# The end of a first stage: a different split of heads, a fused residual, and rows turned group by group

### What does this kernel compute?

```python
def _L0_attn_ref(x, Wv, Wo, Wg, Wb):            # x: (4, 1024, 128), 16 heads of 8
    ...
    def step(S, inp):
        rk_t, wk_t, v_t, g_t, b_t = inp
        pred = jnp.einsum('bhk,bhkd->bhd', wk_t, S)
        err = (v_t - pred) * b_t[..., None]
        S = S + wk_t[..., None] * err[..., None, :]
        o = jnp.einsum('bhk,bhkd->bhd', rk_t, S) * g_t[..., None]
        return (S, o)
    ...
    return out @ Wo.T

x = x + _layernorm(_L0_attn_ref(_layernorm(x), ...))
x = x + _layernorm(_L0_ffn_ref(_layernorm(x), ...))
```

### Which lines change?

VectorE takes 12 heads of the outputs and GpSimd 4; the scan and the steps before keep 11 and 5. The residual is written as y = x + v * rstd in one operation per row block, without the mean of v. A second norm does not see a constant added to a row, so y goes into it as it is, and ScalarE adds -mean * rstd on its own to make x1, which it writes to V and from where it is stored. The second normalising pass signals after each four row blocks, and TensorE turns each group as it is signalled. ScalarE copies a turned group into XA with two operations of 64 partitions x 512 columns in place of eight of 64 x 128.

```diff
+    NDO = 12
+    NQO, KDO, SDO = H - NDO, NDO * DK, NDO * DK * DK
...
         def outputs_dve(dve, step):
-            s0 = ZP[:, 0:SD].rearrange("p (h j k) -> p h j k", h=ND, k=DK)
-            step(dve.tensor_copy(s0, S0[:, 0:ND]))
+            s0 = ZP[:, 0:SDO].rearrange("p (h j k) -> p h j k", h=NDO, k=DK)
+            step(dve.tensor_copy(s0, S0[:, 0:NDO]))
...
-                step(dve.tensor_tensor(x, s0, ph.unsqueeze(2).broadcast_to([P, ND, DK, DK]), ALU.mult))
+                step(dve.tensor_tensor(x, s0, ph.unsqueeze(2).broadcast_to([P, NDO, DK, DK]), ALU.mult))
...
         def outputs_pool(pool, step):
...
-                step(pool.tensor_tensor(x, ph.unsqueeze(2).broadcast_to([P, NQ, DK, DK]), S0[:, ND:H], ALU.mult))
+                step(pool.tensor_tensor(x, ph.unsqueeze(2).broadcast_to([P, NQO, DK, DK]), S0[:, NDO:H], ALU.mult))
...
             sp.wait_ge(x1_ready, 1)
-            sp.dma_start(x1_dram.rearrange("b (c i) d -> (b c) i d", i=L), X[:, :, :]).then_inc(x1_out, 16)
+            sp.dma_start(x1_dram.rearrange("b (c i) d -> (b c) i d", i=L), V[:, :, :]).then_inc(x1_out, 16)
...
         def _(pe):
-            pe.wait_ge(xn1_ready, 1)
             for g in range(NG):
+                pe.wait_ge(xn1_ready, g + 1)
                 if g >= 2:
                     pe.wait_ge(xa_ready, g - 1)
                 turn(xn, g, g)
...
         def _(act):
+            for g in range(NG):
+                act.wait_ge(y_ready, g + 1)
+                for q in range(4 * g, 4 * g + 4):
+                    ins = act.activation(V[:, q, :], X[:, q, :], ACT.Identity, bias=nmr[:, q:q + 1])
+            ins.then_inc(x1_ready, 1)
             for g in range(NG):
                 act.wait_ge(turned, 2 * NG + g + 1)
                 x = PT[g % 2][:, :].rearrange("p (u b c) -> p u b c", u=4, b=B)
                 for a in range(2):
                     r = slice(HALF * a, HALF * a + HALF)
-                    for u in range(4):
-                        s = 4 * g + u + a
-                        ins = act.copy(XA[r, :, s:s + (NC - 1) * L + 1:L], x[r, u])
+                    xa = XA[r, :, a:a + T].rearrange("p b (c l) -> p l b c", l=L)
+                    ins = act.copy(xa[:, 4 * g:4 * g + 4], x[r])
                 ins.then_inc(xa_ready, 1)
...
         def _(dve):
             dve.wait_ge(ph_dve, L + 1)
+            dve.wait_ge(ph_pool, L + 1)
             outputs_dve(dve, run)
...
-            norm_apply(dve, step, nb, vs, vs)
-            step(dve.tensor_tensor(flat(X), flat(X), flat(V), ALU.add))
-            dve.sem_inc(x1_ready, 1)
+            norm_rstd(dve, step, nb)
+            step(dve.scalar_tensor_tensor(nmr[:, :], nb.mv[:, :, 0], -1.0, nb.rstd[:, :], ALU.mult, ALU.mult))
+            for g in range(NG):
+                for q in range(4 * g, 4 * g + 4):
+                    ins = dve.scalar_tensor_tensor(X[:, q, :], V[:, q, :], nb.rstd[:, q:q + 1], X[:, q, :], ALU.mult, ALU.add)
+                step(ins)
+                dve.sem_inc(y_ready, 1)
             norm_stats(dve, step, nb, xs, range(L))
-            norm_apply(dve, step, nb, xs, xns)
-            dve.sem_inc(xn1_ready, 1)
+            norm_rstd(dve, step, nb)
+            for g in range(NG):
+                for q in range(4 * g, 4 * g + 4):
+                    ins = dve.tensor_scalar(xn[:, q, :], X[:, q, :], nb.mv[:, q, 0:1], nb.rstd[:, q:q + 1], ALU.subtract, ALU.mult)
+                ins.then_inc(xn1_ready, 1)
```

More of the change, by code:

```diff
@@ L60, in norm_stats, with norm_rstd @@
     step(ins)
+def norm_rstd(dve, step, nb):
+    for q in range(nb.n):
+        ins = dve.bn_aggr(nb.mv[:, q, :], nb.st[:, q, :])
+    step(ins)
+    step(dve.tensor_copy(nb.var[:, :], nb.mv[:, :, 1]))
+    rsqrt_on_dve(dve, step, nb.var[:, :], nb.rstd[:, :], nb.bits[:, :], nb.half[:, :], bias=LN_EPS)
 def norm_apply(dve, step, nb, src, dst, lo=0, n=None):
@@ L97, in stage_a @@
     BANK = 512
-    assert H == 16 and 2 * SD <= 3 * BANK and 3 * KD <= BANK
+    NDO = 12
+    NQO, KDO, SDO = H - NDO, NDO * DK, NDO * DK * DK
+    assert H == 16 and SDO <= 2 * BANK and 4 * KDO <= BANK and 2 * SD <= 3 * BANK and 3 * KD <= BANK
     with ExitStack() as ctx:
@@ L111, in stage_a @@
         PH = sb("PH", [P, L + 1, 2, D])
-        tmp = sb("tmp", [P, 2 * SD])
+        tmp = sb("tmp", [P, 2 * max(SD, SDO)])
         Zq = sb("Zq", [P, NQ, DK, HZ])
@@ L136, in stage_a @@
         nb = NormBuffers(sb, L)
+        nmr = sb("nmr", [P, L])
         PT = [pb("PT0"), pb("PT1")]
@@ L152, in stage_a @@
             sem("a_xT_ready"), sem("a_projected"), sem("a_v_ready"), sem("a_gb_ready"))
+        y_ready = sem("a_y_ready")
         bv_ready, z_ready, scanned, o_dve, o_pool, x1_ready, xn1_ready, xa_ready = (
@@ L164, in read_dve @@
             z = ZP[:, 0:2 * SD].rearrange("p (h c k) -> p h c k", h=ND, k=DK)
-            t = tmp[:, :].rearrange("p (h c k) -> p h c k", h=ND, k=DK)
+            t = tmp[:, 0:2 * SD].rearrange("p (h c k) -> p h c k", h=ND, k=DK)
             step(dve.tensor_tensor(t, z, keys(R, i, 0, ND).unsqueeze(2).broadcast_to([P, ND, HZ, DK]), ALU.mult))
@@ L180, in step_dve @@
             z = ZP[:, 0:2 * SD].rearrange("p (h a n) -> p h a n", h=ND, a=2)
-            step(dve.tensor_tensor(z, z, tmp[:, :].rearrange("p (h a n) -> p h a n", h=ND, a=2)[:, :, ::-1, :], ALU.add))
+            step(dve.tensor_tensor(z, z, tmp[:, 0:2 * SD].rearrange("p (h a n) -> p h a n", h=ND, a=2)[:, :, ::-1, :], ALU.add))
         def read_pool(pool, step, i):
@@ L204, in outputs_dve @@
         def outputs_dve(dve, step):
-            s0 = ZP[:, 0:SD].rearrange("p (h j k) -> p h j k", h=ND, k=DK)
-            step(dve.tensor_copy(s0, S0[:, 0:ND]))
-            o4 = ZP[:, 2 * BANK:2 * BANK + 4 * KD].rearrange("p (u n) -> p u n", u=4)
+            s0 = ZP[:, 0:SDO].rearrange("p (h j k) -> p h j k", h=NDO, k=DK)
+            step(dve.tensor_copy(s0, S0[:, 0:NDO]))
+            o4 = ZP[:, 2 * BANK:2 * BANK + 4 * KDO].rearrange("p (u n) -> p u n", u=4)
             for u in range(L):
-                x = tmp[:, (u % 2) * SD:(u % 2 + 1) * SD].rearrange("p (h j k) -> p h j k", h=ND, k=DK)
-                ph = PH[:, u + 1, 1, 0:KD].rearrange("p (h k) -> p h k", k=DK)
-                step(dve.tensor_tensor(x, s0, ph.unsqueeze(2).broadcast_to([P, ND, DK, DK]), ALU.mult))
+                x = tmp[:, (u % 2) * SDO:(u % 2 + 1) * SDO].rearrange("p (h j k) -> p h j k", h=NDO, k=DK)
+                ph = PH[:, u + 1, 1, 0:KDO].rearrange("p (h k) -> p h k", k=DK)
+                step(dve.tensor_tensor(x, s0, ph.unsqueeze(2).broadcast_to([P, NDO, DK, DK]), ALU.mult))
                 step(dve.tensor_reduce(o4[:, u % 4, :].rearrange("p (h j) -> p h j", j=DK), x, AX.X, ALU.add))
                 if u % 4 == 3:
-                    step(dve.tensor_tensor(o4, o4, PH[:, u - 2:u + 2, 0, 0:KD], ALU.add))
-                    g = GB[:, u - 3:u + 1, 0:ND].unsqueeze(3).broadcast_to([P, 4, ND, DK])
-                    step(dve.tensor_tensor(O[:, u - 3:u + 1, 0:KD].rearrange("p l (h j) -> p l h j", j=DK),
+                    step(dve.tensor_tensor(o4, o4, PH[:, u - 2:u + 2, 0, 0:KDO], ALU.add))
+                    g = GB[:, u - 3:u + 1, 0:NDO].unsqueeze(3).broadcast_to([P, 4, NDO, DK])
+                    step(dve.tensor_tensor(O[:, u - 3:u + 1, 0:KDO].rearrange("p l (h j) -> p l h j", j=DK),
                                            o4.rearrange("p l (h j) -> p l h j", j=DK), g, ALU.mult))
@@ L223, in outputs_pool @@
             for u in range(L):
-                x = tmpq[:, :, :, :].rearrange("p h k c -> p (h k c)")[:, (u % 2) * NQ * DK * DK:(u % 2 + 1) * NQ * DK * DK]\
-                    .rearrange("p (h j k) -> p h j k", h=NQ, k=DK)
-                ph = PH[:, u + 1, 1, KD:D].rearrange("p (h k) -> p h k", k=DK)
-                step(pool.tensor_tensor(x, ph.unsqueeze(2).broadcast_to([P, NQ, DK, DK]), S0[:, ND:H], ALU.mult))
+                x = tmpq[:, :, :, :].rearrange("p h k c -> p (h k c)")[:, (u % 2) * NQO * DK * DK:(u % 2 + 1) * NQO * DK * DK]\
+                    .rearrange("p (h j k) -> p h j k", h=NQO, k=DK)
+                ph = PH[:, u + 1, 1, KDO:D].rearrange("p (h k) -> p h k", k=DK)
+                step(pool.tensor_tensor(x, ph.unsqueeze(2).broadcast_to([P, NQO, DK, DK]), S0[:, NDO:H], ALU.mult))
                 step(pool.tensor_tensor(x[:, :, :, 0:4], x[:, :, :, 0:4], x[:, :, :, 4:8], ALU.add))
                 step(pool.tensor_tensor(x[:, :, :, 0:2], x[:, :, :, 0:2], x[:, :, :, 2:4], ALU.add))
-                out = O[:, u, KD:D].rearrange("p (h j) -> p h j", j=DK)
+                out = O[:, u, KDO:D].rearrange("p (h j) -> p h j", j=DK)
                 step(pool.tensor_tensor(out, x[:, :, :, 0], x[:, :, :, 1], ALU.add))
                 if u % 4 == 3:
-                    o = O[:, u - 3:u + 1, KD:D]
-                    step(pool.tensor_tensor(o, o, PH[:, u - 2:u + 2, 0, KD:D], ALU.add))
+                    o = O[:, u - 3:u + 1, KDO:D]
```

(16 more changed lines are left out.)

### Where does the old version spend its time?

How to read it: one execution, slowest core, us unless ns; L and a number is a source line. 1 busy time by engine, 2 the same in 40 slices (tenths; PEclk the granted TensorE clock), 3 DMA queues, 4 the chain that set the end, 5 groups by cost and what they waited for, 6 DMA issues and landing times. The chain is left out here.

```text
span 4409.3 us, 106150 instructions
## 1 busy us (share of the span) xinstructions
PE 3807.3 (86%) x39573; PEld 2683.4 (61%) x39573; DVE 3625.8 (82%) x8009; ACT 2779.9 (63%) x5650; POOL 2893.4 (66%) x2909
## 2 busy tenths in 40 slices
PE   1002299999999999999999999999999999789998
PEld 1001167774777757776577756777577775567776
DVE  8988499997999889998899989999799986653334
ACT  1000278885888768886688857888588874543334
POOL 4955299983999749995799938999299970000000
PEclk7555599999999999999999999999999998989999
DMA  0010111120111101111111111111111110000000
GB/s 22 0 19 10 60 35 40 40 63 22 40 40 40 60 25 40 40 40 50 35 40 39 38 44 42 38 40 40 48 38 40 40 35 22 1 6 10 10 10 24
DMA packets 77813, 146.40 MB, mean 33 GB/s; under 512 B 24154, under 2 KB 49940, under 8 KB 75412
## 3 DMA queue, kind: packets, MB, share of 16 engines
q1 hardware_dynamic: 77332, 139.97, 10.9%
HBM read 33.44 MB, written 5.77 MB: 9 GB/s over the span
## 5 line engine op out<-in xcount | busy, mean ns | idle before, releaser
L696 POOL TENSOR_TENSOR b_qk<-b_qk,b_m 128x512 f32<-128x512 f32 x768 | 974.4, 1278 | 323.2 <-DVE b_m L1312 309.7
L703 POOL TENSOR_TENSOR b_qk<-b_qk,b_rn 128x512 f32<-128x512 f32 x768 | 776.6, 1042 | 83.3 <-DVE b_rn L1334 76.0
L789 PE MATMUL b_PQ<-b_wqkv,b_xst 128*128 128x512 f32 x1536 | 791.1, 598 | 38.2 <-POOL b_xst L691 23.7
L1309 DVE TENSOR_TENSOR b_qk<-b_PQ,b_tab 128x512 f32<-128x512 f32 x768 | 529.2, 689 | 113.8 <-ACT b_sq L1075 93.2
L1111 ACT COPY b_PTz<-b_PT 64x512 f32<-64x512 f32 x768 | 443.9, 578 | 239.9 <-PE b_PT L831 235.2
L1075 ACT ACTIVATE b_sq<-b_PQ 128x512 f32<-128x512 f32 x768 | 460.2, 599 | 169.9 <-DVE b_ss L1317 112.6
L807 PEld LDWEIGHTS b_PT<-identf,b_qk 128*128 128x128 f32 x3072 | 370.3, 141 | 318.8 <-issue 295.0
L1312 DVE TENSOR_TENSOR b_m<-b_PQ,b_tab 128x512 f32<-128x512 f32 x768 | 523.1, 681 | 0.0
L1317 DVE TENSOR_REDUCE b_ss<-b_sq 128x8 f32<-128x512 f32 x768 | 503.5, 676 | 0.0
L807 PE MATMUL b_PT<-identf,b_qk 128*128 128x128 f32 x3072 | 473.0, 277 | 3.8 <-ACT b_qTz L1083 2.2
L1083 ACT COPY b_qTz<-b_PT 64x512 f32<-64x512 f32 x768 | 441.1, 574 | 16.1 <-PE b_PT L807 11.4
(11 more groups left out here) (274 smaller groups left out, 7235.7 us busy)
## 6 DMA issues: line engine op xcount, KB each, us to landing
b_VS<-b_V SPq DMA_DIRECT2D x192, 384.0 KB, 3.5
b_VS<-b_V SPq DMA_DIRECT2D x192, 128.0 KB, 3.4
b_wqkv<-in_L_ffn_Wqkv_dram SPq DMA_DIRECT2D x6, 1536.0 KB, 8.1
b_tab<-in_rot_dram SPq DMA_DIRECT2D x6, 1024.0 KB, 8.4
d_w<-in_L_ffn_W_dram SPq DMA_DIRECT2D x32, 128.0 KB, 2.1
b_wo<-in_L_ffn_Wo_dram SPq DMA_DIRECT2D x6, 512.0 KB, 4.2
a_X<-in_L_attn_x_dram SPq DMA_DIRECT2D x1, 2048.0 KB, 8.2
x<-a_X SPq DMA_DIRECT2D x1, 2048.0 KB, 6.8
```

What stands on the lines that cost most here:

```text
L696: pool.tensor_tensor(x, x, m2[:, c % 2, :], ALU.add).then_inc(summed, 1)
L703: pool.tensor_tensor(x, x, rn[:, j % 2, 8 * c:8 * c + 8].unsqueeze(2).broadcast_to([P, 8, DH]), ALU.mult)\
L789: pe.matmul(PQ[c % 2][:, :], xst[:, j % 2, :], wqkv[:, c * 512:(c + 1) * 512], start=True, stop=True)\
L1309: dve.tensor_tensor(qk[:, j % 2, c * 512:(c + 1) * 512].rearrange("p (h d) -> p h d", d=DH), src, ctab, ALU.mult)
```

### How fast was the old version?

| what | before |
|---|---|
| median of 3 runs | 4408.89 us |
| profiled execution, its time | 4411.34 us |
| its span in the profile | 4409.3 us |
| GpSimd's last operation of the outputs (L236) ends | 446.92 us |
| last row statistics of V (L59) end | 452.50 us |
| second normalising pass, X into xn (L73) | 482.07 us, for 8.30 us |
| TensorE turns the first group of xn (L311) | 490.48 us |
| last copy into XA (L405) ends | 508.18 us |
| first load of stage B issued (L628) | 508.44 us |
| first matmul of stage B (L789) | 528.89 us |
| granted TensorE clock from 440 to 520 us | 0.50 |

### What happened to the run time?

The kernel needs nearly the same time, 0.34% less.

The changed kernel took 4394.56 us (median of 7 runs, 4387.38 to 4399.12) beside 4408.89 us before (median of 7, 4405.4 to 4412.23). The ratio is 0.9966, with a 95% interval of 0.9954 to 0.9977: faster by 14.3 us at the medians, and by 10 to 20 us over the interval. The profiled execution took 4392.08 us, its span is 4390.1 us.

A forecast was written before the change was run, and what follows sets the result against it. A serial chain ends the stage, and the next stage loads weights only after its last copy, so savings come off one to one. Terms of 5.3, 2.9 and 14.2 us sum to 22.4 of 4408.9 us: 4387 us, range 4379 to 4395.

The forecast's parts named there:

- Level outputs: Outputs, twelve heads on VectorE and four on GpSimd: groups level, 8.4 us saved, about 3 us given back, leaving 5.3 us.
- The residual in one operation: Between the norms: 9.0 us for 32 operations plus some 0.8 us of hand-overs, against 8.29 and 4.43 us; 2.9 us saved.
- Pass, turns and copies as a pipeline: From the second normalising pass to the last copy: about 12 us as a pipeline instead of 26 us, 14.2 us saved.
- copies of 512 columns take 0.58 us: Copies into XA after turning: 0.58 us each, two per group make 1.2 us, close to VectorE's 1.04 us.
- The rival that the prediction named: Wide copies into XA: sixteen at 2.3 us take 37 us, kernel near 4414 us; chance of slower 0.02.

### Why was the prediction half right?

The forecast was 4387 us in a range of 4379 to 4395 us, faster; the kernel took 4394.56 us, 0.34% less than before (ratio 0.9954 to 0.9977). The direction and the mechanism held, and one term of three was twice too large. The median lies inside the range by 0.4 us while single runs spread from 4387.38 to 4399.12 us, so that it lies inside at all is in part luck.

The main cause of the measured gain is that the end of the first stage is a serial chain and the next stage starts behind it, so 15.03 us taken from the chain (its end, the next stage's first load, moved from 508.44 to 493.41 us) came off the time about one to one: the medians differ by 14.3 us. Three variants with several runs each agree within 3.2 us: with all groups of rows released at once the chain was 8.3 us shorter than before and the median 9.9 us lower, with copies that write four neighbouring words at a time 21.1 and 23.1 us, with copies that write neighbouring columns alone 22.1 and 18.9 us. The parts are these.

- **Level outputs, forecast 5.3 us, measured 5.54 us.** GpSimd's group of four steps fell from 10.31 to 9.24 us, VectorE's grew from 8.65 to 9.26 us. Eight groups made GpSimd end some 8.5 us earlier (446.92 and 438.46 us), and 2.9 us of that went back. VectorE, which used to be done first and took the row statistics while it waited for GpSimd's groups, now takes all of them behind the outputs, as the prediction said; 1.1 us of the 2.9 us is that VectorE now closes its outputs behind GpSimd, at 439.60 us. With only the eleven heads put back, the first load came 5.35 us later.
- **The residual in one operation, forecast 2.9 us, measured 2.38 us.** The 32 operations with two inputs took 10.17 us with their eight hand-overs, 9.8 us were forecast, and 0.2 us went to the small operation that makes -mean * rstd, which the forecast left out. ScalarE's part, 10.31 us for 32 operations, ended 1.4 us behind VectorE's and beside the next statistics, and the store with it, so both cost nothing, as forecast. This term is read in the trace; no run put the residual back alone.
- **Pass, turns and copies as a pipeline, forecast 14.2 us, measured 7.11 us.** The step that failed was "copies of 512 columns take 0.58 us". That was read from a copy that writes neighbouring columns. The copies here write single words 32 columns apart and took 1.03 us. The forecast's own row gave that price: 64 copies of 128 columns in 16.55 us are 1.03 us for every four. The pipeline of eight groups then goes at ScalarE's 2.1 us a group and not at 1.2 us: 19.26 us rather than 12 us. With the same copies sent to neighbouring columns they took 0.58 us and the stretch 12.31 us, so the forecast of the pipeline was right but for this one number. With 64 copies of 128 columns put back the stretch was 19.26 us too: the widening brought nothing. With all groups released at once it was 26.33 us, so without the hand-over by groups nothing of the 7.1 us is left.

The rival that the prediction named, copies that write single words 32 columns apart and run four times slower, 2.3 us each, was the right mechanism with a size far off: 1.8 times, 1.03 us; no row gave the factor four. By its 0.58 us for 512 columns the forecast treated most of the 0.26 us that a narrow copy cost as a fixed part, which a wider copy would pay once. The runs show otherwise: four narrow copies together take 1.03 us, as one wide copy does, because they overlap (they start 0.22 us apart and last about 0.40 us each), so the time goes with the words, some 2 ns for each at either width.

The Trainium skill's page "SBUF — State Buffer", section "Specifications (TRN2)", says that the memory has lines of 16 bytes, wants at least two hits on a line for full bandwidth, and pays for each step to a new line. The runs agree in direction: one word per step of 128 bytes took 1,026 ns, four words (16 bytes) per step 646 ns, neighbouring words 583 ns for 512. They do not test the line itself: a row of XA has 1,025 words, so by that figure a quarter of the runs of four lie in one line and the others across two, and no run tried two words.

### What carries over to other kernels?

A copy's price belongs to its access pattern, not only to its width: take it from a row that writes with the same step, and where there is only one width, do not split it into a fixed cost and a rate by guess. Before widening copies, compare the busy time with the count times the mean of one: where the first is much smaller, as in the kernel before (busy for 16.3 us with 64 copies of 397 ns, 25.4 us in all), the copies overlap, and a fixed part may be hidden already. When a scatter of rows feeds from PSUM, order the elements so that the written side gets runs of neighbouring words and let the reading side jump: with runs of four words that took 6.1 us from the last stretch with the same number of copies. Where two engines share a loop, level their groups, but ask what the engine that used to wait did in its gaps: 2.9 of 8.5 us came back here.

### What did the runs show that was not expected?

- **What lies behind the change scatters as much as the change is worth.** From the next stage's first matmul to the end of the span it was 3880.4 us before (4409.3 less 528.89), 3876.0 us with the change, and with the same instructions behind that point 3870.8 us with all rows released at once and 3883.4 us with copies into neighbouring columns: 12.6 us apart. So the profiled spans differ by 19.2 us where the chain gave 14.8 us, and single totals can't rank variants that differ by 5 us; the markers at the end of the stage can: the second pass began between 473.84 and 474.34 us in all five kernels that are the same up to there. Within one kernel the span goes with the granted TensorE clock, its mean over the span as a share of full speed: of 13 later runs of the kernel before, the three at 0.933 took 4404.2 to 4405.3 us and the four at 0.928 or 0.929 took 4413.7 to 4414.8 us. What makes the clock differ from run to run stays open.
- **ScalarE adds a per-row constant to 128 columns a little more slowly than VectorE makes its scaled addition of two inputs.** Within a group of four, ScalarE's operations start 0.29 to 0.31 us apart and VectorE's 0.26 to 0.27 us apart. ScalarE just keeps up: VectorE hands a group over every 1.29 us, and ScalarE's four operations take 1.28 us. Its 10.31 us for 32 operations is thus VectorE's pace. Work moved to ScalarE is free here because it has nothing else to do in that stretch.
